# First attention of a fused block: steps taken in pairs, and keys projected twice

## The edit

Two steps are now one round, and a batch has four rounds. In a round TensorE transposes the weights of the first late step, does the main fills, transposes the weights of the second late step, does the tail fill, computes the scores of both steps, and then the value products of both late steps (6 steps behind in place of 7). There are four tiles for transposed weights in place of two. The fills are spread over all four rounds; the keys are projected in two fills of two heads, each with its columns doubled in the weights, so that both partition halves come out of the product and ScalarE copies each in one piece. ScalarE, VectorE and GpSimd go by rounds as well. The keys' weights in the input are twice as long.

The core of the diff (the new loops are given without the lines that they replace; helper functions hold the old bodies):

```diff
-EXP_LAG, SUM_LAG, NORM_LAG, PV_LAG, OUT_LAG, LN_LAG = 1, 2, 3, 7, 11, 14
+PV_LAG, OUT_LAG, XO_LAG, A_DRAIN = 6, 10, 12, 12
...
-A_PROJECTIONS = {0: [], 1: [("q", 4, 0), ("q", 4, 1)], 2: [("q", 4, 2), ("k", 1, 0)], 3: [("q", 4, 3), ("v", 1, 0)]}
+A_FILLS = {
+    0: ([("q", 4, 2, 0), ("q", 4, 3, 0)], [("gate", 1, 0, 1)]),
+    1: ([("xT", 1, 0, 2), ("out", 1, 0, 0)], [("v", 1, 0, 0)]),
+    2: ([("q", 4, 0, 1), ("q", 4, 1, 1)], [("k", 2, 0, 1)]),
+    3: ([("out", 1, 0, 0)], [("k", 2, 1, 1)]),
+}
...
-        wk = sb("wk", [P, A_KV * A_HD])
+        wk = sb("wk", [P, A_KV, 2, A_HD])
...
-        wT = [sb(f"wT{r}", [P, TILES, 2, P]) for r in range(2)]
+        wT = [sb(f"wT{r}", [P, TILES, 2, P]) for r in range(2 * A_GROUP)]
...
                 elif kind == "k":
-
-                    for a in range(2):
-                        for half in range(2):
-                            ins = nc.scalar.activation(
-                                kT[pb][A_HD * half:A_HD * (half + 1), :, :].rearrange("p (k a) n -> p k a n", a=2)[:, :, a, :],
-                                bank[A_HD * a:A_HD * (a + 1), :].rearrange("p (k n) -> p k n", k=2), ACT.Copy)
-                    ins.then_inc(read[kind], 1)
+                    nc.scalar.activation(kT[pb][:, 2 * m:2 * m + 2, :], bank[:, :], ACT.Copy).then_inc(read[kind], 1)
...
+            def weights_copied(n, r):
+
+                for hp in range(2):
+                    act.wait_ge(wT_made, 2 * n + hp + 1)
+                    wait(act, pv_done, 2 * (n - A_GROUP) + hp + 1)
+                    nc.scalar.activation(wT[2 * r + hp][:, :, :, :], banks[4 + hp][:, :], ACT.Copy).then_inc(wT_read, 1)
+
+            def exponentials(n, s):
+
+                act.wait_ge(sub_done, n + 1)
+                e = E[s % E_RING]
+                nc.scalar.activation(e[:, :, :, :], e[:, :, :, :], ACT.Exp).then_inc(exp_done, 1)
...
+                for s, p, quarter in pairs(turn):
+                    n, late = A_STEPS * i + s, s - PV_LAG
                     if exists(turn, s, PV_LAG):
+                        weights_copied(n - PV_LAG, 0)
+                    if exists(turn, s, 1):
+                        exponentials(n - 1, s - 1)
+                    filled(p, A_FILLS[quarter][0])
+                    if beside:
+                        beside(s)
                     if exists(turn, s, PV_LAG):
+                        weights_copied(n - PV_LAG + 1, 1)
+                    filled(p, A_FILLS[quarter][1])
+                    if beside:
+                        beside(s + 1)
+                    if quarter == 0 and prepares(turn, p):
+                        gate_exponential(PAIR * i + p + 1)
+                    if quarter == 1 and prepares(turn, p):
                         gated_input(PAIR * i + p + 1)
+                    if exists(turn, s, PV_LAG):
+                        values_weighted(i, late)
+                    if exists(turn, s):
+                        exponentials(n, s)
+                    if exists(turn, s, PV_LAG):
+                        values_weighted(i, late + 1)
+                    if quarter % 2 == 0 and exists(turn, s, XO_LAG):
+                        closed(i, (s - XO_LAG) // A_KV)
+                    if quarter == 2 and prepares(turn, p, 2):
+                        middle_tap(PAIR * i + p + 2)
+                    if quarter == 0 and prepares(turn, p):
+                        outer_taps(PAIR * i + p + 1)
...
+                        maximum(n, s)
+                    if exists(turn, s, A_GROUP):
+                        total_inverted(j - 1, 1 - r)
+                    if exists(turn, s):
+                        subtracted(n, s)
+                    if closes:
+                        statistics(i, (s - OUT_LAG) // A_KV)
+                    if exists(turn, s):
+                        maximum(n + 1, s + 1)
+                        subtracted(n + 1, s + 1)
+                    if quarter == 3 and prepares(turn, p, 2):
+                        gate_weights(PAIR * i + p + 2)
+                    if exists(turn, s):
+                        summed(n, s, j, r)
...
                     elif kind == "k":
-                        ins = nc.tensor.matmul(dst, wk[:, P * k:P * (k + 1)], hT[:, :], start=True, stop=True)
+                        ins = nc.tensor.matmul(dst, wk[:, 2 * m + k, :, :], hT[:, :], start=True, stop=True)
...
+                for s, p, quarter in pairs(turn):
+                    main, tail = A_FILLS[quarter]
+                    n, late = A_STEPS * i + s, s - PV_LAG
+                    if exists(turn, s, PV_LAG):
+                        weights_turned(n - PV_LAG, late)
+                    fill(s, p, main)
+                    if beside:
+                        beside(s)
+                    if exists(turn, s, PV_LAG):
+                        weights_turned(n - PV_LAG + 1, late + 1)
+                    fill(s, p, tail)
+                    if beside:
+                        beside(s + 1)
                     if exists(turn, s):
+                        scores(i, s)
+                        scores(i, s + 1)
+                    if exists(turn, s, PV_LAG):
+                        values(i, turn, late, 0)
+                        values(i, turn, late + 1, 1)
```

More of the change, by code:

```diff
@@ L115, in stage_a_banks @@
     order = []
[L116 to L129, removed]
-    return SharedBanks(order, pre, stride, ("o", "out"))
-A_PROJECTIONS = {0: [], 1: [("q", 4, 0), ("q", 4, 1)], 2: [("q", 4, 2), ("k", 1, 0)], 3: [("q", 4, 3), ("v", 1, 0)]}
+    for s in range(0, A_STEPS, A_GROUP):
+        p, quarter = divmod(s // A_GROUP, A_KV)
+        order += [(s - OUT_LAG) // A_KV if kind == "out" else (kind, per * (p + ahead) + m)
+                  for part in A_FILLS[quarter] for kind, per, m, ahead in part]
+        order = [("out", f) if isinstance(f, int) else f for f in order]
+        order += [("o", s - PV_LAG), ("o", s + 1 - PV_LAG)]
+    pre = [("xT", 0), ("gate", 0), ("q", 0), ("q", 1), ("k", 0), ("k", 1), ("xT", 1)]
+    stride = {"xT": PAIR, "gate": PAIR, "k": 2 * PAIR, "q": 4 * PAIR, "v": PAIR, "o": A_STEPS, "out": A_SLOTS}
+    return SharedBanks(order, pre, stride, ("o", "out"))
+A_FILLS = {
[4 rows of a table added]
+}
 F_PREPARED = {
@@ L409, in layer_at, with pairs @@
             return lambda local: (PAIR * it + local) // BATCH
[L411 to L419, removed]
+        def pairs(turn):
+            for s in range(0, A_STEPS if turn != "drain" else A_DRAIN, A_GROUP):
+                yield (s, *divmod(s // A_GROUP, A_KV))
         def exists(turn, s, lag=0):
@@ L652, in convolution, with normalise_chunks @@
                 nc.gpsimd.tensor_tensor(out=conv[:, 2, :], in0=conv[:, 1, :], in1=conv[:, 2, :], op=ALU.add).then_inc(conv_set, 1)
+            def normalise_chunks(j, r):
+                shares(j, r)
+                factors(j, r)
+                pool.wait_ge(coef_set, 2 * j + 2)
+                for at in range(A_GROUP):
+                    e = E[(A_GROUP * (r % (E_RING // A_GROUP)) + at) % E_RING]
+                    nc.gpsimd.tensor_tensor(
+                        out=e[:, :, :, :], in0=e[:, :, :, :],
+                        in1=coef[r % 2][:, 2, A_REP * at:A_REP * (at + 1), :].unsqueeze(3).broadcast_to([P, A_REP, CHUNKS, CHUNK]),
+                        op=ALU.mult).then_inc(normed, 1)
@@ new lines, in closing_statistics @@
+            def closing_statistics(j, r):
+                wait(pool, y_step, 2 * j + 2)
+                nc.gpsimd.tensor_tensor(out=rstd[r][:, 0:1], in0=mv[r][:, 1:2], in1=eps[:, 0:1], op=ALU.add).then_inc(eps_added, 1)
+                wait(pool, eps_added, j + 1)
+                wait(pool, xo_set, j - 1)
+                nc.gpsimd.tensor_tensor(out=rstd[r][:, 1:2], in0=rstd[r][:, 0:1], in1=halves[:, 0:1],
+                                        op=ALU.pow).then_inc(rstd_set, 1)
+                nc.gpsimd.tensor_tensor(out=rstd[r][:, 2:3], in0=mv[r][:, 0:1], in1=minus[:, 0:1], op=ALU.mult).then_inc(shift_set, 1)
+                pool.wait_ge(rstd_set, j + 1)
+                pool.wait_ge(shift_set, 2 * j + 1)
+                nc.gpsimd.tensor_tensor(out=rstd[r][:, 3:4], in0=rstd[r][:, 2:3], in1=rstd[r][:, 1:2], op=ALU.mult).then_inc(shift_set, 1)
@@ L654, in a_body @@
             def a_body(i, turn, beside=None):
-                for s, slot, p, tile, g in steps(i, turn, beside):
-                    if tile == 0 and g == 2 and prepares(turn, p):
+                for s, p, quarter in pairs(turn):
+                    if quarter == 0 and prepares(turn, p):
+                        gate_denominator(PAIR * i + p + 1)
                         convolution(PAIR * i + p + 1)
[L658 to L687, removed]
@@ new lines, in a_body @@
+                    if quarter % 2 == 1 and exists(turn, s, OUT_LAG):
+                        at = (s - OUT_LAG) // A_KV
+                        closing_statistics(A_SLOTS * i + at, at % 2)
+                    if exists(turn, s):
```

(196 more changed lines are left out.)

134 lines of the change are left out of this document (20 added, 114 removed).

## The program it belongs to

```python
h = _dynamic_conv(hidden_states, ...)         # 3 taps, times a gate that depends on the batch
q = (h @ w_q.T)                               # 16 heads of 64
k = (h @ w_k.T)                               # 4 heads of 64, each used by 4 query heads
v = (h @ w_v.T)
kc = k.reshape(B, NH, C, SPLIT, HD)           # 4 chunks of 64 keys
scores = einsum('bhqd,bhckd->bhcqk', q, kc) * HD ** -0.5
w = softmax(scores, axis=-1)                  # within each chunk
chunk_out = einsum('bhcqk,bhckd->bhcqd', w, vc)
sum_w = w.sum(axis=-1, keepdims=True)
out = (chunk_out * sum_w).sum(axis=2) / (sum_w.sum(axis=2) + 1e-09)
return out @ w_o.T                            # then x = layernorm(x + out)
```

## The kernel as it stood

| | before |
|---|---|
| median time | 1372.63 us |
| profiled execution, its time / its span | 1375.34 us / 1373.5 us |
| busy over the span: PE, VectorE (DVE), ScalarE (ACT), GpSimd (POOL) | 90%, 82%, 71%, 78% |
| busy in 200 to 400 us, inside the first attention: PE, DVE, ACT, POOL | 187.08, 170.75, 141.31, 126.76 us of 200 |
| granted TensorE clock there | 1.00 |
| 200 to 500 us: softmax weights multiplied (one a step) | 64 times in 300 us |
| the same stretch: idle time of PE before value products, before q projections | 10.6 us, 8.9 us |
| ScalarE: copy of half a step's transposed weights; of one key piece (four a batch); of a query projection | 595, 591, 599 ns |
| ScalarE: output of the closing norm; the two outer taps of the convolution; copy of x with its sum | 482; 512 and 509; 386 and 194 ns |

### One profiled run, no edit

One profiled execution on the slowest core, in us unless ns is written; L12 is line 12 of the kernel. 1 busy time (PEld: TensorE's weight loads), 2 busy tenths in 40 slices (PEclk: granted clock), 3 DMA queues, 4 the chain that ended last, 5 costly groups with the idle time before them and its releaser, 6 DMA issues.

```text
span 1373.5 us, 37019 instructions
## 1 busy us (share of the span) xinstructions
PE 1234.7 (90%) x12288; PEld 966.9 (70%) x12288; DVE 1126.7 (82%) x2210; ACT 974.5 (71%) x1804; POOL 1068.3 (78%) x1431
## 2 busy tenths in 40 slices
PE   4599999999999999998679999999999999999985
PEld 3477777777777777777457777777777777777764
DVE  3589888888888888886688888888888988989873
ACT  4467667677676676665568788888888787878761
POOL 1866666666667666658799999999999999999961
PEclk9799999999999999999999999999999999999997
DMA  5000000000000000000111121111122112121110
GB/s 174 1 8 13 7 14 13 12 11 11 10 11 11 8 8 10 9 9 15 43 40 44 43 49 46 41 47 46 43 52 52 46 45 52 41 51 47 44 36 24
DMA packets 87053, 44.15 MB, mean 32 GB/s; under 512 B 43908, under 2 KB 80176, under 8 KB 86960
## 3 DMA queue, kind: packets, MB, share of 16 engines
q1 hardware_dynamic: 86960, 42.95, 12.2%
HBM read 19.86 MB, written 6.29 MB: 19 GB/s over the span
## 4 chain that ended last, share of the span: by engine, by line
POOL 39%; PE 24%; issue 22%; DVE 8%; ACT 3%; SPq 2%; POOLq 1%; DMA 0%; DVEq 0%; ACTq 0%
POOL rnorm L716 9%; POOL probs L668 7%; POOL kT L705 7%; POOL probs L766 4%; POOL kT L719 3%; PE bank L1453 2%; PE bank L1373 2%; PE bank L1432 2%; PE bank L1414 2%; PE bank L1488 2%; PE bank L1334 2%; PE bank L1347 2%; PE bank L1307 1%; PE bank L1502 1%; SPq L479 1%
## 5 line engine op out<-in xcount | busy, mean ns | idle before, releaser
L668 POOL TENSOR_TENSOR probs<-probs,coef 128x1024 f32<-128x1024 f32 x128 | 242.0, 1902 | 5.0
L716 POOL TENSOR_TENSOR rnorm<-norm,halves 128x8 f32<-128x8 f32 x128 | 213.7, 1669 | 10.7
L1078 DVE TENSOR_REDUCE mx<-bank 128x8 f32<-128x512 f32 x256 | 160.2, 668 | 33.5 <-PE bank L1347 33.5
L845 ACT ACTIVATE wT<-bank 128x512 f32<-128x512 f32 x256 | 138.2, 595 | 60.4 <-PE bank L1334 60.2
L1053 DVE TENSOR_REDUCE sums<-probs 128x16 f32<-128x1024 f32 x128 | 152.1, 1211 | 27.3 <-ACT probs L860 27.3
L860 ACT ACTIVATE probs<-probs 128x1024 f32<-128x1024 f32 x128 | 135.5, 1058 | 50.4 <-DVE probs L1086 50.0
L705 POOL TENSOR_TENSOR kT<-qT 128x512 f32<-128x512 f32 x128 | 163.7, 1279 | 6.9 <-DVE qT L1127 6.9
L1086 DVE TENSOR_TENSOR probs<-bank,mx 128x512 f32<-128x512 f32 x256 | 163.0, 678 | 0.3
L1347 PE MATMUL bank<-kT,qT 64*128 64x256 f32 x1024 | 147.2, 406 | 17.1 <-DVE probs L1086 17.1
L1373 PE MATMUL bank<-wT,v 128*64 128x128 f32 x2048 | 140.1, 279 | 24.4 <-ACT qT L816 11.4
L1373 PEld LDWEIGHTS bank<-wT,v 128*64 128x64 f32 x2048 | 109.5, 136 | 61.3 <-ACT wT L845 27.8
(11 more groups left out here) (130 smaller groups left out, 3126.4 us busy)
## 6 DMA issues: line engine op xcount, KB each, us to landing
probs<-f_v SPq DMA_DIRECT2D x96, 128.0 KB, 2.3
res<-stage_x SPq DMA_DIRECT2D x48, 128.0 KB, 3.7
xn<-in_x SPq DMA_DIRECT2D x16, 128.0 KB, 2.1
xr<-in_x SPq DMA_DIRECT2D x16, 128.0 KB, 2.1
stage_x<-xo SPq DMA_DIRECT2D x32, 64.0 KB, 1.6
hn<-stage_x SPq DMA_DIRECT2D x32, 64.0 KB
mn<-mid SPq DMA_DIRECT2D x64, 32.0 KB
stage_x<-yo SPq DMA_DIRECT2D x16, 128.0 KB, 2.1
```

Of the source, the lines that this page charges most:

```text
L668: nc.gpsimd.tensor_tensor(out=e[:, :, :, :], in0=e[:, :, :, :], in1=coef[r][:, 2, A_REP * ng:A_REP * (ng + 1), :].unsqueeze(3).broadcast_t ...
L716: nc.gpsimd.tensor_tensor(out=rnorm[:, at], in0=norm2[:, 1, at], in1=halves[:, 0:F_HEADS], op=ALU.pow).then_inc(rnorm_set, 1)
L845: nc.scalar.activation(wT[hp][:, :, :, :], banks[4 + hp][:, :], ACT.Copy).then_inc(wT_read, 1)
L1078: ins = nc.vector.tensor_reduce(m[:, 2 * k:2 * k + 2, :], both[k][:, :].rearrange("p (h c k) -> p h c k", h=2, c=CHUNKS), AX.X, ALU.max)
```

## A guess before measuring

TensorE set the old pace; in the new order a ring through VectorE and ScalarE would bind: rounds of 8.8, 10.3, 9.5 and 9.3 us, some 37.9 a batch against 37.5, 16 times 0.3 to 0.4 us lost: 1377 us, range 1352 to 1396.

## Timing with the edit

The kernel now needs 1.3% less time.

The changed kernel takes 1355.28 us (1354.57 to 1355.73, 4 runs) against 1372.70 us in the same job (1371.99 to 1375.02, 4 runs): a ratio of 0.9871, with a 95% interval of 0.9859 to 0.9884. It is 17.4 us faster; 5 us slower had been forecast.

What follows compares the result with a forecast made beforehand.

Steps and rivals of the forecast that it cites:

- 0.95 us of TensorE work: First attention: projecting the keys a second time was to add about 0.95 us of PE work a batch, 15 us in all.
- a new ring: Scores, VectorE's maxima and subtractions, ScalarE's exponential and main-fill copy, tail fill, next scores: 9.5 us against 9.0 of PE work.
- 8.8, 10.3, 9.5 and 9.3 us, some 37.9 a batch: Forecast lengths of the four rounds of a first-attention batch in the changed kernel, set against 37.5 us a batch before.
- the error of the sign: The forecast had the changed kernel about 5 us slower; its chances were 0.38 faster, 0.14 within 0.2%, 0.48 slower.
- the second round: Round after outer taps and closing norm's output: weight copies 6.7 us after scores, exponential 1.1 later, next scores at about 10.3.
- its 9.3: Forecast length in us of the fourth round of a batch, given without a sum of its own.
- 35.1 us a batch: TensorE's work in a first-attention batch of 8 steps before the change, as the prediction took it.
- 37.5: Length in us of a first-attention batch before the change, from 64 steps in 300 us.
- the other side: Faster case: ScalarE reaches its exponentials sooner, PE runs at about 36.3 us a batch, about 1354 us; chance of faster 0.38.
- the 2.4 us of waits: TensorE's waits per batch before the change, mostly before projections and value products; at most 39 us in all, not all expected to go.

## Looking back

### Why the prediction was wrong

- **Main cause.** Before the change TensorE waited once a batch (1.28 us; 2.80 in the first; 20.8 us over the stage) for the convolution's gated input before it could project the queries: the gate passed through ScalarE, GpSimd and VectorE one step too late, and ScalarE itself stood 2.22 us for its sum. The new order has the gated input ready 3.7 us ahead of the projections, and the wait is gone. With only the gate's denominators and its sum moved one step forward in the old kernel (GpSimd and VectorE, nothing else) the time is 1351.1 us; with the gated input made late again in the changed kernel it is 1368.3 us, against 1355.3 for the change and 1372.7 before it.
- **What the rest of the change is worth.** The pairing, the new places of the fills and the doubled keys together are about even. Old order with the gate sooner: 36.53 us a batch; new order: 36.70; new order with the keys projected once: 36.25 (1350.3 us). So the doubled keys cost about 0.45 us a batch, where 0.95 us of TensorE work, all on the path, had been counted; the pairing and the new places of the fills give back 0.3. The shares depend on the order in which one takes the parts.
- **Right: there is a new ring.** Scores, maxima and subtractions, exponential, copy of the main fill, tail fill, next scores: the prediction said that this, not TensorE's work, would set the rounds. A copy of about 0.52 us added on ScalarE inside the ring made three rounds of four longer and cost 22 us; 1.1 us a batch more of TensorE work, from scores and values that alternate again, cost nothing (1356.3 us).
- **Wrong: the lengths of the rounds.** The prediction added up the four rounds of a batch as "8.8, 10.3, 9.5 and 9.3 us, some 37.9 a batch". The mechanism was right and its terms were too long. Measured are 8.69, 9.98, 9.37 and 8.87 us, 36.91 in that batch; the batches in between have 8.62 and 9.66 for the first two, and the mean is 36.70. 16 times 1.0 to 1.2 us is 16 to 19 us, the error of the sign. In the second round, that of the outer taps and the closing norm, ScalarE came to its weight copies 6.49 us after the scores (6.17 in the batches in between), not 6.7, and the rest took 3.49 us, not 3.6. In the third it starts the exponential 6.71 us after the scores, as forecast, and only the rest is 0.1 us shorter. The fourth, with an output projection and half of the keys, is not the ring's: it has 8.64 us of TensorE work and one wait of 0.23 us for ScalarE's copy of the value products. The prediction gives no sum for its 9.3; its pieces at the sizes of the old order come to 9.1. With scores and values alternating it is 8.88 us of work without a wait, because the transposes next to a projection take 0.88 to 0.98 us, not 1.03.
- **Not counted: TensorE's work became less.** The prediction had 35.1 us a batch and 0.95 more for the keys; measured are 35.3 before and 34.2 after, since longer stretches of one kind of product and the transposes next to a projection are shorter. As the ring sets three rounds, this did not decide the time.
- **Wrong: the old batch.** The 37.9 us were set against 37.5, taken from 64 steps counted in 300 us. From one output projection to the same one ten batches on it is 37.86 us. Counting is good to one step, 4.7 us in 300, which is more than the effect: 0.36 us a batch, 6 us in all, came from this alone.
- **Luck in the other side.** If ScalarE came to its exponentials sooner, the prediction said, the batch would take 36.3 us and the kernel about 1354. ScalarE did come sooner in the second round, but the batch takes 36.70 us and TensorE still waits 2.5 us in it. That 1355.3 lies so near is owed to the old batch, which was too short by as much.
- **What was not asked.** The waits of the old order stood in the profile as 10.6 and 8.9 us ahead of value products and query projections, and the prediction took them together as "the 2.4 us of waits", of which it did not expect all to go. It did not ask which chain ended each of them and whether the new order keeps that chain. The list of ScalarE in the change has the gated input one round ahead of the query projections, which speaks for the largest of them to go.

### What to carry to other kernels

Before a reordering is judged, follow each wait of the bounding engine to the chain that ends it, and try to start that chain sooner in the old order: here two moved conditions gave the gain of a rewrite. In a list that is worked through in order, an instruction can stand too early as well as too late: with the gated input moved too, ScalarE stood 3.92 us for it and the gain was gone. And take the period of a loop from one instruction to the same one many turns later, not from counts in a window.

### What the runs showed of the hardware

- One long stretch of the same matmuls is cheaper than two short ones. Two stretches of 8 score matmuls, with value matmuls in between, take 2 x 1.066 us, one of 16 takes 1.927: 0.20 us for the additional change of kind. For value matmuls it is 2 x 1.025 against 1.898: 0.15 us. By the shapes in the trace the scores use 64 rows of the array (`64*128`), the values 64 columns (`128*64`), the rest all of it. The Trainium skill, page "TensorEngine Tiling (Array Packing)", section "Key Properties", says that a change of tiling mode drains the engine, without a duration; these differences agree with it, though no run here takes the drain apart from other costs of a change.
- Neighbouring instructions of ScalarE overlap: two copies with means of 596 ns each take 1.06 to 1.08 us, and an added one of 0.62 us lengthened a round by 0.52. Sums of such means are too long by about a tenth.
